# A two-layer network with 16-head attention: nine of the last group's 64 exponential tiles on VectorE, three of them within that group

### What is the reference?

```python
q, k, v = (heads(q), heads(k), heads(v))
att = jnp.einsum('bhqd,bhkd->bhqk', q, k) * scale
att = jax.nn.softmax(att, axis=-1)
y = jnp.einsum('bhqk,bhkd->bhqd', att, v)
y = y.transpose(0, 2, 1, 3).reshape(b, t, c)
return y @ w_out
```

### What does the change do?

Three more tiles of the last group, two of `kt` 14 and one of `kt` 13, go to VectorE. It has no group after this one to prepare, so it makes them while the last group is at work, in a half-sized round that is numbered as group 16. TensorE issues their scores at steps 4, 6 and 8 of the last group and their products in `attend_late`, placed at unit 12; the unit after it, `attend_end`, has three tiles of ScalarE. The last group then has 55 tiles for ScalarE in place of 58, all groups together 931 in place of 934, and the triples are 311 in place of 312.

```diff
     V_ORDER_FIRST = ((KV, 0), (KV, 3), (KV, 2), (KV, 1), (KM, 0), (KM, 1))
     V_STEPS_FIRST = (11, 12, 13, 14, 15, 18)
     NORMS_UNIT, BOUND_UNIT, VALUE_UNITS = 1, 2, (3, 6)
+    V_LATE = ((KM, 3), (KM, 2), (KM - 1, 0))
+    V_STEPS_LATE = (4, 6, 8)
+    LATE_UNIT = KM - 2
     FLAG_EXP = 16
     EARLY = 4
     KEY_BANK = (0, 3, 3, 5)
...
         done_out = sem("done_out")
 
         def tiles_before(k):
-            return 0 if k == 0 else HG * NKT + (k - 1) * TILES
+            return 0 if k == 0 else HG * NKT + (k - 1) * TILES - (len(V_LATE) if k == GROUPS else 0)
 
         ALL = tiles_before(GROUPS)
         TRIPLES = (ALL + W - 1) // W
...
             return bank[KEY_BANK[j] if s else QUERY_BANK[j]]
 
         def v_tiles(k):
+            if k == GROUPS:
+                return V_LATE
             return V_ORDER[(k - 1) % 3] if k > 1 else V_ORDER_FIRST
 
         v_at = {tiles_before(k) // W + (V_STEPS[k % 3] if k else V_STEPS_FIRST)[t]: (k + 1, t)
                 for k in range(GROUPS - 1) for t in range(NV)}
+        v_at.update({tiles_before(GROUPS - 1) // W + V_STEPS_LATE[t]: (GROUPS, t) for t in range(len(V_LATE))})
 
         def tile_at(m):
             if m < HG * NKT:
                 return 0, m // HG, m % HG
             k, i = divmod(m - HG * NKT, TILES)
             kt, h = divmod(i, HG)
+            if k + 1 == GROUPS - 1 and kt == KM - 1:
+                return k + 1, kt, h + 1
             return (k + 1, kt, h) if kt < KM else (k + 1, kt, h + 2)
 
         def products_at(m):
...
             return k * NKT + kt + (1 if k and kt >= V_VALUES[k % 3] else 0)
 
         def units_in(k):
-            return NKT if k == 0 else NKT - 1
+            return NKT if k == 0 else NKT - 2 if k == GROUPS - 1 else NKT - 1
 
         def unit_end(k, u):
             return min(tiles_before(k) + HG * u + HG - 1, tiles_before(k + 1) - 1)
...
                 for k in range((NQ - 1) * G, GROUPS - 1):
                     group(k)
                 v_term(1)
+                v_read(GROUPS, 0)
                 v_term(2)
+                v_read(GROUPS, 1)
                 v_scale(GROUPS - 1, 1)
+                v_read(GROUPS, 2)
+                v_split(GROUPS, 0)
+                v_term(0)
+                v_term(1)
+                v_term(2)
+                v_scale(GROUPS, 0)
 
                 dve.wait_ge(S["pv_mm"], NKT * GROUPS)
                 dve.wait_ge(y_packed[1], 16 * HG * (2 * NQ - 1) + 16)
...
                     if r == 3:
                         pe.wait_ge(S["x1_ready"], NC + g + 1)
 
+            def last_kt(k, h):
+                if k == 0:
+                    return KV
+                if k == GROUPS - 1:
+                    return KM - 1 if h else KM - 2
+                return KM
+
             def value(k, kt, h, p):
                 return pe.matmul(bank[6 + k % 2][32 * h:32 * h + HD + 1, :], v_aug[:, kt, HG * (k % G) + h, :], p,
-                                 start=(kt == 0), stop=(kt == (KM if k else KV)))
+                                 start=(kt == 0), stop=(kt == last_kt(k, h)))
 
             def attend(k, kt):
                 first = tiles_before(k) + HG * kt
...
                         value(k, kt, h, v_exp[k % 2][t // 3][:, CH * (t % 3):CH * (t % 3 + 1)])
                 for h in range(2, HG):
                     mm = value(k, KM, h, pair_probs[:, (last - HG + 1 + h) % (W * PR), :])
+                mm.then_inc(S["pv_mm"], 1)
+
+            def attend_late():
+
+                k = GROUPS - 1
+                pe.wait_ge(S["v_done"], 2 * k + 1)
+                for t in range(NV):
+                    kt, h = v_tiles(k)[t]
+                    if kt == KM:
+                        value(k, kt, h, v_exp[k % 2][t // 3][:, CH * (t % 3):CH * (t % 3 + 1)])
+                for t, (kt, h) in enumerate(V_LATE):
+                    mm = value(k, kt, h, v_exp[GROUPS % 2][0][:, CH * t:CH * (t + 1)])
+                mm.then_inc(S["pv_mm"], 1)
+
+            def attend_end():
+
+                k = GROUPS - 1
+                pe.wait_ge(S["exps_done"], TRIPLES)
+                for h in range(1, HG):
+                    mm = value(k, KM - 1, h, pair_probs[:, (ALL - HG + h) % (W * PR), :])
                 mm.then_inc(S["pv_mm"], 1)
 
             def score(k, kt, h, b):
...
                         pe.wait_ge(q_rest_in, 16 * NB)
                 else:
                     pe.wait_ge(S["v_read"], NV * (k - 1) + t)
-                score(k, kt, h, 6 + k % 2).then_inc(S["v_scores"], 1)
+                score(min(k, GROUPS - 1), kt, h, 6 + k % 2).then_inc(S["v_scores"], 1)
 
             def scores(n):
                 if n == 0:
...
                     channel_mix(k, mix_units.index(u))
                 if k and u == V_VALUES[k % 3]:
                     attend_v(k)
+                if k == GROUPS - 1 and u == LATE_UNIT:
+                    attend_late()
 
             def step(n, unit):
 
...
                 while k < GROUPS and unit_end(k, u) < W * (n - lag):
                     if not ahead:
                         extras(k, u)
-                    if k and u == NKT - 2:
+                    if k == GROUPS - 1 and u == NKT - 3:
+                        attend_end()
+                    elif k and u == NKT - 2:
                         attend_mixed(k)
                     else:
                         attend(k, u)
```

### Where does the old version spend its time?

How to read it: one execution, slowest core, us unless ns; L and a number is a source line. 1 busy time by engine, 2 the same in 40 slices (tenths; PEclk the granted TensorE clock), 3 DMA queues, 4 the chain that set the end, 5 groups by cost and what they waited for, 6 DMA issues and landing times.

```text
span 560.6 us, 10395 instructions
## 1 busy us (share of the span) xinstructions
PE 509.2 (91%) x3875; PEld 163.5 (29%) x3875; DVE 460.0 (82%) x583; ACT 494.4 (88%) x514; POOL 80.7 (14%) x103
## 2 busy tenths in 40 slices
PE   6998998689999999999999998989898999999986
PEld 6547998542111111111111111111111112121212
DVE  7699994673998989898988898998999888989822
ACT  2289775189999999999999999999999999999994
POOL 7247777240010000000000000000000000000000
PEclk9998999799999999999999999999999999999999
DMA  8324664216200000000000000000000000001000
GB/s 255 113 64 127 181 173 104 77 39 163 61 5 2 6 1 6 1 5 4 5 5 2 5 1 6 1 6 0 6 1 6 2 6 0 6 1 43 3 23 20
DMA packets 17234, 21.52 MB, mean 38 GB/s; under 512 B 3324, under 2 KB 10270, under 8 KB 17184
## 3 DMA queue, kind: packets, MB, share of 16 engines
q1 hardware_dynamic: 15712, 18.29, 12.1%
q0 software_dynamic: 1472, 2.56, 1.8%
HBM read 12.51 MB, written 3.60 MB: 29 GB/s over the span
## 4 chain that ended last, share of the span: by engine, by line
PE 35%; ACT 33%; issue 20%; DVE 7%; DMA 3%; POOL 1%; SPq 1%; ACTq 0%; DVEq 0%; POOLq 0%
ACT probs L684 29%; PE psum L1414 15%; PE psum L1452 7%; PE psum L1282 3%; PE psum L1268 2%; DVE region_q L1048 1%; PE psum L1503 1%; PE psum L1501 1%; PE psum L1177 1%; PE psum L1489 1%; DMA buf_b<-rows,take_row 1%; DVE stats L735 1%; ACT region_k L591 1%; ACT region_k L589 1%; SPq L348 1%
## 5 line engine op out<-in xcount | busy, mean ns | idle before, releaser
L684 ACT ACTIVATE probs<-psum 128x1536 f32<-128x1536 f32 x312 | 422.3, 1525 | 5.7 <-PE psum L1452 5.2
L1414 PE MATMUL psum<-probs,v_aug 128*9 128x512 f32 x1868 | 250.8, 595 | 0.0
L1452 PE MATMUL psum<-region_k 32*128 32x512 f16 x1024 | 130.5, 384 | 31.7 <-ACT probs L684 28.3
L1048 DVE SCALAR_TENSOR_TENSOR region_q<-region_q 128x1536 f32<-128x1536 f32 x90 | 157.0, 1745 | 0.9 <-issue 0.4
L1452 PEld LDWEIGHTS psum<-region_k 32*128 32x128 f16 x1024 | 31.4, 91 | 271.8 <-ACT probs L684 237.7
L1030 DVE TENSOR_SCALAR region_q<-psum 128x512 int32<-128x512 f32 x90 | 61.7, 686 | 15.0 <-PE psum L1452 14.7
L1054 DVE SCALAR_TENSOR_TENSOR wkv_in<-region_q 128x1536 f32<-128x1536 f32 x30 | 52.6, 1753 | 0.6
L1414 PEld LDWEIGHTS psum<-probs,v_aug 128*9 128x9 f32 x1868 | 28.9, 88 | 64.1 <-issue 50.5
L1414 PE MATMUL psum<-wkv_in,v_aug 128*9 128x512 f32 x180 | 31.1, 594 | 0.0
L1036 DVE TENSOR_SCALAR region_q<-region_q 128x1536 int32<-128x1536 int32 x30 | 28.8, 960 | 2.1
L1040 DVE TENSOR_SCALAR region_q<-region_q 128x1536 int32<-128x1536 int32 x30 | 28.8, 960 | 1.0
(11 more groups left out here) (190 smaller groups left out, 391.2 us busy)
## 6 DMA issues: line engine op xcount, KB each, us to landing
region_q<-in_expert_w SPq DMA_DIRECT2D x23, 256.0 KB, 2.7
region_k<-wkv_in SPq DMA_DIRECT2D x18, 128.0 KB, 2.7
region_q<-in_expert_w SPq DMA_DIRECT2D x1, 2048.0 KB, 9.7
xs<-in_x SPq DMA_DIRECT2D x4, 256.0 KB, 3.7
rows<-xn SPq DMA_DIRECT2D x4, 256.0 KB, 5.9
buf_b<-moe SPq DMA_DIRECT2D x4, 256.0 KB, 3.8
xn<-y_work SPq DMA_DIRECT2D x60, 16.0 KB
out<-xs SPq DMA_DIRECT2D x3, 256.0 KB, 2.4
```

Source lines behind the costliest of these rows:

```text
L684: act.activation(pair_probs[:, s:s + w, :], psum[:, b:b + w, :], ACT.Exp, scale=math.log(2.0) / UNIT).then_inc(S["exps_done"], 1)
L1048: step(dve.scalar_tensor_tensor(v_sum, v_sum if i else v_mant, EXP_POLY[i], v_mant, ALU.add, ALU.mult))
L1414: return pe.matmul(bank[6 + k % 2][32 * h:32 * h + HD + 1, :], v_aug[:, kt, HG * (k % G) + h, :], p, start=(kt == 0), stop=(kt == (KM if k ...
L1452: return pe.matmul(bank[b], k_stack[rows, g, P * kt:P * (kt + 1)], q_stack[rows, g, r * CH:(r + 1) * CH], start=True, stop=True)
```

### What were the times without the change?

| what | value |
|---|---|
| time, median of 3 runs | 563.37 us (562.46 to 564.38) |
| the profiled execution: its own time, its span | 562.31 us, 560.6 us |
| granted TensorE clock, mean | 0.989 of full speed |
| PE, ACT, DVE busy, share of the span | 91%, 88%, 82% |
| L684, the exponentials of ScalarE | 312 instructions, 422.3 us busy, idle before them 5.7 us |
| L1414, the products with values | 1868 + 180 instructions (two for each tile), 250.8 + 31.1 us busy |
| L1030, VectorE reads a score tile | 90 instructions, mean 686 ns |
| VectorE and ScalarE from 540 to 552 us | 0.00 us busy, 12.00 us busy |

### What happened to the run time?

Change in run time: -0.26%.

The kernel with the change takes 561.67 us (median of 20 runs, 560.81 to 563.68), and the kernel before, run beside it, 563.69 us. The ratio is 0.9974, with a 95% interval from 0.9963 to 0.9985, which is 1.5 us less (0.8 to 2.1 us). The two medians lie 2.0 us apart, and the two means (562.10 and 563.58 us) 1.5 us, as the ratio says.

What follows compares the result with a forecast made beforehand. ScalarE's exponentials pace the last group, then TensorE sets the end: 1.35 us gained, less 0.5 to 0.9 us for head 0's second late tile, leaves 0.5 to 0.9 us. From 563.4 to 562.6 us, range 561.3 to 564.0.

Steps and rivals of the forecast that it cites:

- one wait of 1.34 us: Last group: TensorE's last scores wait for one ScalarE exponential less and can go at 549.13 instead of 550.48 us.
- its two writes: VectorE in the last group: its last write of today moves from 535.8 to 537.2 us, its late round ends near 547.
- The way to a slower kernel: Last group: a late score delays VectorE's round to 551.5 us, TensorE's last products wait, kernel takes 565.2 us; slower 0.07.
- the second of them costs some 0.5 to 0.9 us more by running alone: TensorE's late products: five late tiles hold two of head 0, the second costing 0.5 to 0.9 us more.

### Why was the prediction right in its time and short by half in its gain?

**What sets the end.** The prediction said that TensorE's last scores wait for ScalarE, that the change takes one wait of 1.34 us out, and that the end then belongs to TensorE. This held. Counted from VectorE's transpose of group 14, the last 24 product instructions start at 22.26 us before and 20.92 us after, and the first transpose of the last group comes at 25.27 and 23.91 us. The main cause of the measured gain of 1.5 us (0.8 to 2.1 us) is this earlier start, 1.34 us. Seen from ScalarE: its last full exponential ends at 23.23 us before and 21.89 us after, and behind it the products need 1.90 us in both kernels. It comes from two things together: three tiles moved to VectorE, and the products of VectorE's tiles moved ahead of unit 12, into the time in which TensorE had waited for the last full exponential. With the same tiles on VectorE but the products put behind unit 12, the stretch was 24.80 us, so 0.89 us of the gain was gone; the kernel took 563.35 us, at a ratio of 1.0002 to the kernel before (0.9989 to 1.0014), which leaves room for the 0.47 us that the stretch still gained. With only one late tile, which saves ScalarE its short last exponential and leaves the last full one where it was, and with the products in the last unit, the stretch stayed at 25.27 us.

**VectorE in time.** The prediction put its two writes at 537.2 and 547 us and the late products at 549.4. The trace has them end at 538.57 and 548.33 and the products start at 551.24; less the 1.79 us by which this profiled execution was late from its start (530.32 against 528.53), they are 536.8, 546.5 and 549.45. The margin is 2.9 us. The way to a slower kernel, products that wait for VectorE, did not come about. Its price of 565.2 us does not add up either: products that start at 551.5 in place of 549.4 make 562.6 + 2.1 = 564.7 us.

**The step that failed** is the term "the second of them costs some 0.5 to 0.9 us more by running alone", said of the two late tiles that belong to head 0. It cost nothing: the last 24 product instructions took 2.89 us in the chain, where they had taken 2.91. The prediction looked at the five late tiles by themselves, which do hold two of head 0. But the last unit now has no tile of head 0, and over the late products and the two units behind them every head has three tiles, as before. With the same 24 instructions all behind the last full exponential they took 2.76 us, which is what six instructions of one head take one after the other, so the fifth tile adds nothing. (A kernel with two late tiles, where four late products, one for each head, and all four heads in the last unit follow, had a stretch of 23.98 us. It does not settle this, since its last eight products waited for a longer last exponential.) With the fifth tile's product sent to head 1, which then has four tiles for head 0's two, the stretch grew from 23.91 to 24.60 us. So the mechanism behind the term, that products of one head follow one another, is real, and it was charged where the heads were balanced. Without the term the forecast would have been a gain of 1.35 us, and the stretch shows 1.36.

The Trainium skill, TensorEngine Tiling (Array Packing), section Key Properties, says that tiles of the array operate independently and can load weights and multiply in parallel. The trace agrees for products of different heads, each of which writes its own 32 rows of the accumulator: eight instructions of four heads take 1.04 us, of which each is listed with about 0.6 us.

**The time.** 562.6 us was forecast, 561.67 us was measured, within the range of 561.3 to 564.0 us. The forecast gain was 0.5 to 0.9 us, the measured one 1.5 us by the ratio and 1.36 us in the trace. The ratio is 0.26% under one, less than 0.3% as the forecast held likeliest; its interval reaches to 0.37%.

### What carries over to other kernels?

Work on a tail is worth what it does to the start of the last run of work that nothing else covers: here, moving ten instructions into a wait gave about two thirds of the gain, and one short exponential fewer at the very end gave none, because the last full one had not moved. A chain of waits can show a run of instructions as one piece and hide a wait inside it, so read the idle times of its rows too. Before a variant is to decide between two theories, ask what else would hold its end back: the kernel with two late tiles could not have been clearly faster than the changed one, whichever theory was true. Where work runs side by side in lanes, count what each lane has up to the next wait, over all the units up to it; a unit that looks unbalanced costs nothing if its neighbour is unbalanced the other way. Compare short effects between two events within the trace, not by spans.

### What did the runs show of the hardware?

**The clock at the start of an execution moved these traces by more than the change did.** The first 36 us are the same work in all six profiled kernels, yet GpSimd's first gather starts at 34.1 to 34.3 us in three of them and at 35.9 to 36.0 us in the other three. The windows from 14 to 20 us (busy time and instructions by engine, then the granted TensorE clock) show it, of the kernel before and then of the changed one:

```profile
14.00:16.00 2.00, 2.00 (x20) 2.00 (x20) 0.00 (x0) 0.60 (x1) 1.83 (x5) 1.00 1.09 367
16.00:18.00 2.00, 2.00 (x11) 1.35 (x11) 1.02 (x4) 0.00 (x0) 1.90 (x4) 1.00 0.84 294
18.00:20.00 2.00, 2.00 (x6) 0.95 (x5) 0.79 (x3) 0.60 (x1) 0.46 (x1) 1.00 0.15 55
```

```profile
14.00:16.00 2.00, 2.00 (x20) 2.00 (x20) 0.00 (x0) 0.60 (x1) 1.83 (x5) 1.00 1.09 356
16.00:18.00 2.00, 2.00 (x9) 1.49 (x10) 0.73 (x3) 0.00 (x0) 1.92 (x4) 0.64 0.89 321
18.00:20.00 2.00, 2.00 (x4) 0.96 (x3) 1.30 (x4) 0.00 (x0) 0.53 (x2) 0.51 0.08 29
```

From 14 to 16 us both have a busy TensorE at 2.4 GHz, with the same instructions. Between 16 and 20 us the second falls to 1.2 GHz (0.64 and 0.51 of full speed in the two windows), without an idle moment of TensorE in the 2 us ahead of it, and its matmuls of 512 columns stretch (2.06 us for a pair, where the kernel before took 1.10 us). The kernels with the late products behind unit 12 (0.63 and 0.52 in the same windows) and with two late tiles (0.84 and 0.50) fell too, and those with one late tile and with the tile on head 1 did not (1.00 and 1.00). Why an execution goes one way or the other stays open. The 20 times of the kernel before spread over 3.5 us and those of the changed kernel over 2.9 us. This start explains 1.8 us between the profiled executions before and after, and the other times hint at the same: of the kernel with the late products behind unit 12, six runs had a mean granted clock of 0.985 or less and took 563.33 to 564.13 us, and four had more and took 561.34 to 562.35 us. Of the 35 runs of the kernel before beside it, only five had 0.985 or less. Above 0.985 the means are 561.95 us (4 runs) and 562.56 us (30 runs), 0.6 us apart, near the 0.47 us of the stretch, where the ratio over all runs shows nothing. So the ratios of the experiments, with intervals of 0.6 us to either side, are read together with the stretches.

**Products of one head and of four.** Instructions of the same head start 0.43 us apart, while eight over four heads take 1.04 us together, 0.13 us each. A run of them lasts as long as its fullest head: 24 instructions took 2.76 us with six on each head and no wait among them, and 3.60 us with eight on one.
